# A two-layer perceiver block: another order in the routing tail, experts chosen by marking, and two crossed context blocks

**Profiler page.** One profiled execution on the slowest core, in us unless ns is written; L12 is line 12 of the kernel. 1 busy time (PEld: TensorE's weight loads), 2 busy tenths in 40 slices (PEclk: granted clock), 3 DMA queues, 4 the chain that ended last, 5 costly groups with the idle time before them and its releaser, 6 DMA issues. The chain is left out here.

```text
span 2308.7 us, 48152 instructions
## 1 busy us (share of the span) xinstructions
PE 2183.6 (95%) x19151; PEld 1640.5 (71%) x19151; DVE 1070.8 (46%) x2908; ACT 346.7 (15%) x807; POOL 249.5 (11%) x298
## 2 busy tenths in 40 slices
PE   7999999999689999999977999999999999999798
PEld 6788888888578888888855676676666766555443
DVE  4665335444534444444424445454454544465623
ACT  0000011111011111111101212122212212121110
POOL 0000000000034333344320000000000000001102
PEclk9999999999799999999998999999999999998799
DMA  7234420000269999999984321311203213400134
GB/s 267 89 97 151 112 89 11 18 9 19 101 209 330 329 328 332 332 334 326 328 274 143 105 87 36 105 66 48 92 31 105 86 37 146 173 11 29 44 126 151
DMA packets 84432, 329.23 MB, mean 143 GB/s; under 512 B 11039, under 2 KB 11807, under 8 KB 74992
## 3 DMA queue, kind: packets, MB, share of 16 engines
q1 hardware_dynamic: 65456, 284.15, 34.5%
q0 software_dynamic: 16576, 39.50, 6.9%
q10 hardware_dynamic: 2304, 4.20, 0.5%
HBM read 278.04 MB, written 51.18 MB: 143 GB/s over the span
## 5 line engine op out<-in xcount | busy, mean ns | idle before, releaser
L627 PEld LDWEIGHTS psum<-work,arena 128*128 128x128 f32 x3072 | 354.4, 193 | 31.7 <-issue 30.8
L627 PE MATMUL psum<-work,arena 128*128 128x128 f32 x3072 | 355.0, 276 | 1.4 <-ACT work L1692 1.4
L391 PEld LDWEIGHTS psum<-work,arena 128*128 128x128 f32 x2560 | 292.6, 194 | 8.6 <-issue 8.2
L391 PE MATMUL psum<-work,arena 128*128 128x128 f32 x2560 | 294.0, 277 | 3.4 <-DMA arena<-in_q 2.2
L1813 POOL TENSOR_TENSOR small<-small 128x1 f32<-128x1 f32 x136 | 72.1, 530 | 1997.3 <-issue 892.9
L702 PE MATMUL psum<-work,arena 128*128 128x257 f32 x1024 | 234.0, 382 | 0.8 <-DVE arena L1358 0.8
L1567 ACT COPY work<-psum 128x512 f32<-128x512 f32 (+1 forms) x214 | 112.8, 553 | 791.1 <-PE psum L302 711.8
L725 PE MATMUL psum<-work 128*128 128x512 f32 x512 | 225.7, 594 | 6.0 <-ACT work L1567 5.3
L397 PE MATMUL psum<-arena,work 128*128 128x512 f32 x448 | 209.8, 622 | 2.8 <-issue 2.2
L702 PEld LDWEIGHTS psum<-work,arena 128*128 128x128 f32 x1024 | 190.7, 191 | 28.1 <-issue 1.2
L635 PE MATMUL psum<-arena,work 128*128 128x512 f32 x384 | 180.3, 605 | 2.0 <-DVE work L1309 2.0
(11 more groups left out here) (211 smaller groups left out, 2182.0 us busy)
## 6 DMA issues: line engine op xcount, KB each, us to landing
arena<-in_experts SPq DMA_DIRECT2D x64, 2304.0 KB, 9.7
expert_rows<-work SPq DMA_DIRECT2D x8, 2304.0 KB, 9.1
work<-in_ctxT SPq DMA_DIRECT2D x32, 514.0 KB, 4.1
work<-in_ctx SPq DMA_DIRECT2D x32, 512.0 KB, 3.7
work<-in_ctx_tail SPq DMA_DIRECT2D x32, 450.0 KB, 3.4
arena<-in_experts SPq DMA_DIRECT2D x8, 1024.0 KB, 15.3
arena<-in_qkv SPq DMA_DIRECT2D x1, 6144.0 KB, 19.1
work<-expert_rows SPq DMA_DIRECT2D x21, 256.0 KB, 2.7
```

Source lines behind the costliest of these rows:

```text
L391: done = nc.tensor.matmul(to[:, n * P:(n + 1) * P], w[:, j, at:at + P], src[:, j * P:(j + 1) * P], start=(j == 0), stop=(j == KD - 1))
L627: done = nc.tensor.matmul(to[:, n * P:(n + 1) * P], w[:, at:at + P], xgT[e % 2][:, j * P:(j + 1) * P], start=(j == 0), stop=(j == KD - 1))
```

**Old kernel.**

- median of 3 runs: 2293.89 us (2293.4 to 2301.66)
- profiled execution: 2310.49 us, span 2308.7 us
- TensorE busy: 2183.6 us, 95%
- VectorE busy: 1070.8 us, 46%
- mean granted clock of TensorE: 0.972
- `attn0` output projection, tile 6, 32 matmuls (L456): 7.17 us
- cast, compare, sum, cast of the choice, tile 7 (L929 to L938): 626.06 to 628.42 us
- first gather of rows for an expert (L1820): issued at 634.97 us; median 3.3 us from issue to landing
- first `gate_up` matmul: 642.02 us
- experts' stage: 642 to 1193 us, 326 to 334 GB/s in most slices
- VectorE take of one context chunk (L1386): 746 ns mean

**Task.**

```python
# layer 0, experts: 64 experts, 8 for each token, at most 128 tokens for one expert
probs = softmax(x @ gate_w.T)                       # 1024 tokens x 64
topk_p, topk_i = top_k(probs, 8)
topk_p = topk_p / sum(topk_p)
pos = (running count of the tokens sent to the expert) - 1
y = (silu(rows @ w_gate) * (rows @ w_up)) @ w_down  # for each expert, on its rows
out[token] = sum over its 8 experts of topk_p * y   # rows with pos >= 128 dropped

# layer 1, cross-attention: 16 heads of 64
attn = softmax(q . k / 8)                           # over 257 context rows
out = (attn . v) @ Wo.T + bo
```

**Patch.** In `attn0`, the normalisation of tile 6 moves behind VectorE's take of tile 7's attention output, and the transposes, logits, choice and positions of tile 6 move behind the last output projection, into the functions that route tile 7. Tile 7's normalised rows get a buffer of their own, `xr_last`. The choice of 8 of 64 writes -1 over the eight largest probabilities (`match_replace`) and tests the sign, where it looked up indices and compared them with a table. In the experts the fourth pass of `slots_of` moves behind the first `gate_up`. In the cross-attention of layer 1, the last sequence of each tile computes the first context block of output chunks 0 and 1, then the second block of both.

```diff
# buffers: iota64, chosen, wrest and eq go; marked (64) and xr_last (512) come; TABLES0 is 4, not 5
# attention_pe, last tile of attn0
                 tile(turn=False, route=0)
-                turned_rows = turn_routed(pe, c)
                 values()
-                router_logits(pe, c, turned_rows)
                 project_out()
-                slot_positions(pe, c)
                 return
         def route_pe(pe, c):
             turned = turn_routed(pe, c)
+            router_logits(pe, c, turned)
+            turned = turn_routed(pe, c, xr_last)
+            slot_positions(pe, c)
             router_logits(pe, c, turned)
             slot_positions(pe, c)
# attention_dve, last tile of attn0
                 tile(TILES - 2, ln=False, route=TILES - 3)
+                take_out()
                 normalise_routed(dve, TILES - 2)
-                take_out()
-                take_router_logits(dve, c)
-                choose_slots(dve, c)
                 for half_ in range(2):
                     add_to_x(TILES - 1, half_)
                 dve.drain()
                 nc.vector.tensor_copy(step, step).then_inc(s_end["attn0"], 1)
-                normalise_routed(dve, TILES - 1)
-                note_slots(dve, c, TILES - 2)
+                normalise_last(dve)
                 return
         def route_dve(dve, c):
-            take_router_logits(dve, c)
-            choose_slots(dve, c)
-            note_slots(dve, c, TILES - 1)
+            for i in (TILES - 2, TILES - 1):
+                take_router_logits(dve, c)
+                choose_slots(dve, c)
+                note_slots(dve, c, i)
+        def normalise_last(dve):
+            layernorm(dve, TILES - 1, xr_last, s_xr)
# choose_slots
             nc.vector.max(ranked, prob)
             dve.drain()
-            nc.vector.max_index(chosen_u, ranked, prob)
+            nc.vector.match_replace(marked, ranked, prob, -1.0)
+            dve.drain()
+            nc.vector.tensor_single_scalar(selb, marked, 0.0, ALU.is_lt).then_inc(s_sel, 1)
+            nc.vector.tensor_single_scalar(sel, marked, 0.0, ALU.is_lt)
             nc.vector.tensor_reduce(rsum, ranked, AX.X, ALU.add)
             dve.drain()
-            nc.vector.tensor_copy(wrest[:, 0:TOPK], chosen_u)
             nc.vector.reciprocal(rinv, rsum)
             dve.drain()
-            eqv = eq.rearrange("p (r e) -> p r e", r=TOPK)
-            nc.vector.tensor_tensor(eqv, iota64.unsqueeze(1).broadcast_to([P, TOPK, EXPERTS]),
-                                    wrest[:, 0:TOPK].unsqueeze(2).broadcast_to([P, TOPK, EXPERTS]), ALU.is_equal)
-            dve.drain()
-            nc.vector.tensor_reduce(sel, eq.rearrange("p (r e) -> p e r", r=TOPK), AX.X, ALU.add)
-            dve.drain()
-            nc.vector.tensor_copy(selb, sel).then_inc(s_sel, 1)
# experts_pe
-            for e in range(4):
+            for e in range(3):
                 slots_of(e, 0)
             turn(0, 0)
             gate_up(0, 0)
+            slots_of(3, 0)
             turn(1, 0)
# cross_pe, called for the last sequence of each tile
+            def mix_last(turned):
...
+                wait(pe, s_tp_free, turned[0])
+                pair = [bank[PROJ + (c.proj.n + j) % 2] for j in range(2)]
+                for j in range(2):
+                    wait(pe, s_proj_free, c.proj.value(1 - j))
+                    product(pair[j], j, 0)
+                wait(pe, s_tp_free, turned[1])
+                for j in range(2):
+                    product(pair[j], j, 1).then_inc(s_proj, 1)
+                    c.proj.add()
+                for j in range(2, KD):
+                    def emit(to):
+                        product(to, j, 0)
+                        return product(to, j, 1)
+                    pe_project(pe, c, emit)
...
                 turn_weights(lambda: None if final else pe_turn_xn(pe, c, 1))
-                turned = c.tp.value()
-                mix(SEQS - 1, turned)
+                mix_last((c.tp.value(1), c.tp.value()))
# take_routed (ScalarE) takes the rows to store as an argument; route_act calls it for tiles 6 and 7
```

More of the change, by code:

```diff
@@ L160, in build @@
         csum, vrest, vrestT, vrw_part = carve(work, 13312, KD * B, HD // 4, 2 * P, P)
-        router0, iota64, tokens, tri, ones = carve(arena, 32768, KD * EXPERTS, EXPERTS, TILES * 3, P // 2, P // 2)
+        router0, tokens, tri, ones = carve(arena, 32768, KD * EXPERTS, TILES * 3, P // 2, P // 2)
         (posm,) = carve(work, 2 * D, TILES * EXPERTS)
@@ L167, in build @@
             work, 3 * D, TILES * CAP // 2, TILES * CAP // 2, D, D, D, D, INTER, INTER, INTER, D, D)
[L168 to L171, removed]
+        (logit, prob, sel, ranked, wsel, marked, selb, cumb, xr, xr_last, xrT) = carve(
+            arena, 29696, EXPERTS, EXPERTS, EXPERTS, TOPK, EXPERTS, EXPERTS, EXPERTS // 2, EXPERTS // 2, D, D, D)
         selb, cumb, slotinfo, tri, ones = (b.bitcast(BF16) for b in (selb, cumb, slotinfo, tri, ones))
@@ L316, in pe_turn_xn, with turn_routed @@
                 pe_project(pe, c, emit, banks)
-        def turn_routed(pe, c):
+        def turn_routed(pe, c, rows=xr):
             c.xr.add()
@@ L321, in turn_routed @@
             for part in range(2):
-                pe_transpose(pe, c, [xr[:, (part * 2 + j) * P:(part * 2 + j + 1) * P] for j in range(2)])
+                pe_transpose(pe, c, [rows[:, (part * 2 + j) * P:(part * 2 + j + 1) * P] for j in range(2)])
             return c.tp.value()
@@ L728, in mix, with product @@
                     pe_project(pe, c, emit)
+            def mix_last(turned):
+                b = SEQS - 1
+                c.ctxr[b % 2].add(16)
+                wait(pe, s_ctxr[b % 2], c.ctxr[b % 2].value())
+                def product(to, j, kc):
+                    at = kc * D + j * P
+                    return nc.tensor.matmul(to, ctxr[b % 2][:, at:at + P], pT1[:, kc * 4 * P:(kc + 1) * 4 * P],
+                                            start=(kc == 0), stop=(kc == 1))
+                wait(pe, s_tp_free, turned[0])
[12 more added lines that the diff above has]
+                    pe_project(pe, c, emit)
             def out_heads(half_):
@@ L1568, in act_take, with take_routed @@
             done.then_inc(s_tp_free, 1)
-        def take_routed(act, c, i):
+        def take_routed(act, c, i, rows=xr):
             c.xr.add()
             wait(act, s_xr, c.xr.value())
-            act.dma_start(xn_d[bass.ds(i * P, P), :], xr).then_inc(s_xn_d, 16)
+            act.dma_start(xn_d[bass.ds(i * P, P), :], rows).then_inc(s_xn_d, 16)
             act.dma_start(x_d[bass.ds(i * P, P), :], x[:, bass.ds(i * D, D)]).then_inc(s_x_d, 16)
@@ L1677, in attention_act @@
                 exps()
-                take_routed(act, c, TILES - 2)
                 return
@@ L1686, in route_act @@
         def route_act(act, c):
-            take_routed(act, c, TILES - 1)
+            take_routed(act, c, TILES - 2)
+            take_routed(act, c, TILES - 1, xr_last)
         def experts_act(act, c):
@@ L1764, in moe1_act @@
                     act_take(act, c, wT)
-        TABLES0, TABLES1 = 5, 9
+        TABLES0, TABLES1 = 4, 9
         @block.tensor
@@ L1929, in _ @@
             load(router0, "router0", KD, s_w["tables0"])
-            for to, name in ((iota64, "iota64"), (tokens, "tokens"), (tri, "tri"), (ones, "ones")):
+            for to, name in ((tokens, "tokens"), (tri, "tri"), (ones, "ones")):
                 sp.dma_start(to, t[name]).then_inc(s_w["tables0"], 16)
@@ L2088 @@
         "router0": transposed(a["L0_ffn_gate_w"]),
-        "iota64": np.tile(np.arange(EXPERTS, dtype=np.float32), (P, 1)),
         "iota128": np.tile(np.arange(CAP, dtype=np.float32), (P, 1)),
```

**Outcome.** Faster: a run takes 0.51% less time than it did.

| | before | after |
|---|---|---|
| median of 15 runs | 2298.06 us (2290.56 to 2303.01) | 2285.31 us (2280.94 to 2291.93) |
| profiled execution's span | 2308.7 us | 2289.8 us |
| TensorE busy | 2183.6 us | 2180.0 us |
| VectorE busy | 1070.8 us | 1056.9 us |
| mean granted clock of TensorE | 0.972 | 0.975 |

The ratio is 0.9949, 95% interval 0.9936 to 0.9961: 11.7 us of 2298, between 9.0 and 14.7. The medians themselves differ by 12.75 us.

The account below looks back on a forecast made before the run. It took a chain through TensorE, VectorE and ScalarE to bound the tail, and a nearly always busy TensorE the cross-attention. 9 + 1.8 + 3, near 14 us, gave 2280 us, 8 times in 10 between 2273 and 2288.

Parts of the forecast that it names:

- The routing of tile 6 behind the last projection: Tail before the experts: projection starts sooner, tile 6's routing joins tile 7's; slots noted by 621.9, not 630.9: 9 us saved.
- the case that was called likely: Last projection starts after some 3 us of gap, at full clock; last addition to x ends near 606.3, not 616.0.
- the case that the clock falls: Last projection of the tail: TensorE's clock falls all the same, and 6.5 us are saved instead of 9.
- Two routings in a row instead of one: Tail, after the last normalisation: routings of tiles 6 and 7 sum to 11.8 us, where one took 10.9.
- The first turn 1.8 us earlier, and all of it kept, as TensorE is full afterwards: Experts' start: without waiting for the fourth slot pass, the first turn starts 1.8 us earlier relative to the notes, kept.
- The crossed blocks: Cross-attention, each last sequence: 0.75 us copy wait goes, about 0.35 wait for VectorE comes; net 0.4, times eight, 3 us.
- The shorter choice in the other tiles is off the path: Routing of the other tiles: the shorter choice is off the path, as TensorE never waited for it there.
- The way to no gain: Experts' stage at some 330 GB/s, DMA engines 0.9 busy: if transfers set its end, earlier start is swallowed, 2295 us.

Follow-up runs that it names:

- the fourth kernel: The changed kernel with the choice of 8 of 64 by indices and a table comparison again, new order kept: 2284.50 us against 2296.65, ratio 0.9949.

**Why the prediction was right, and which of its terms were off.**

Forecast was 2280 us from 2293.89, 14 us less, in the range 2273 to 2288; measured was 2285.31, 12.75 us below the 2298.06 of the kernel before run beside it. Of the 5.3 us between forecast and measurement 4.2 are the kernel before, which was slower in this comparison. The main cause of the gain is the tail between layer 0's self-attention and its experts: its last projection started 4.29 us behind the positions of tile 5 instead of 11.67, and the tail fell from 62.13 us to 54.96 (61.62 and 62.14 in two more traces with the old tail, 54.53 with the new tail alone). The second cause is the crossed blocks, which took 4.0 us out of layer 1's cross-attention. With the crossing alone the kernel gained 4.8 us (1.8 to 7.6), with the tail alone 9.9 us (6.7 to 13.3). From the traces, 7.2 and 4.0 make 11.2 us; the ratio says 11.7, between 9.0 and 14.7.

The forecast's sum was 9 for the routing, 1.8 for the first turn and 3 for the crossing. The traces before and after give 6.5, 0.6 and 4.0. So the total came close in part by luck: two terms were too large and one too small.

*The routing of tile 6 behind the last projection: 9 us saved, 6.5 if the clock falls.* The mechanism was right, and the case that was called likely did not come. The forecast had the last addition to x end near 606.3 us instead of 616.0, with the projection likely at full clock. From tile 5's positions to that addition it took 14.49 us instead of 21.39, 6.9 us less, because the 32 matmuls of the projection took 10.16 us with the granted clock at 0.50, the 1.2 GHz level, in their first stretch, where 7.17 was reckoned. Up to the last slot note it was 6.5 us less (29.82 for 36.37), which is the forecast's figure for the case that the clock falls. Behind the same idle gap of about 2.66 us the projection took 10.16, 9.88, 8.86 and 7.17 us in four kernels that share this order; in the last the clock was 1.00 and that stretch took 11.52 us, 9.9 less than before, close to the forecast's 9.7. The old order is no fixed time either: in two traces of the kernel before, the same program, the projection took 9.68 and 8.28 us. So this step is not one time but a draw, and the prediction should have weighted it as one; by the means of the four traces and of three with the old order (21.39, 19.98, 21.42) that stretch gained 7.6 us. The Trainium skill, "TensorE: Matmul & The Clock Gate", Part 1, says that the gate follows how busy the array has recently been, and that the number of slow matmuls at such a ramp differs between runs of the same kernel. The two traces of the kernel before agree, with 9.68 and 8.28 us for the same 32 matmuls.

*Two routings in a row instead of one: 11.8 us for 10.9.* Right in kind, and 0.9 us too dear. From the end of the last normalisation to the end of the last slot note two routings took 10.9 us (616.84 to 627.74), as one had before (620.01 to 630.90). The marking pays for the second. With the choice by indices put back in the new order, the chain from the last addition to the last slot note took 18.66 us instead of 15.33: the marking saves 3.33 us there, 1.67 for each routing, where 1.6 was forecast. So of the 7.2 us that the tail lost, 3.3 are the marking's and 3.8 are the new order's, at the low clock, with the slot pass. The forecast's own parts, 606.3, 4 and 11.8, end at 622.1 and not at its 621.9, which is 8.8 us and not 9.

*The first turn 1.8 us earlier, and all of it kept, as TensorE is full afterwards.* This is the step that failed. The turn did come nearer to the end of the last note, 7.54 us instead of 9.26. But the stretch from the last slot note to the first down matmul was 25.76 us before and 25.14 after, 0.6 us less. With the fourth slot pass alone put back in front it was 25.65. Over four traces with the pass moved it took 24.56 to 25.14 us, mean 24.95, and over four with it in front 25.65 to 26.73, mean 25.99: about 1.0 us of the 1.7 was kept. Two things took the rest. The pass used to run in TensorE's idle time and now stands between full matmuls, where it takes 0.34 us. And the first 48 gate and up matmuls start earlier and ran longer, 7.75 us on the mean of four traces against 7.32. In the trace after they took 7.95 us, and TensorE had 0.68 of its clock on average over 637 to 645 us; with the pass put back in front they took 6.99 us and it had 0.82 over the 8 us from their start. The pass and the clock in the trace after:

```profile
644.95 0.34 PE L605 MATMUL psum<-work 128*128 128x6 bf16 x8
```

```profile
637.00:645.00 8.00, 7.84 (x51) 7.86 (x51) 0.00 (x0) 0.50 (x2) 0.96 (x1) 0.68 0.13 38
```

This second part is no firm figure, as two traces of the kernel before took 7.09 and 8.07 us for the same 48 matmuls. "TensorE is full" was true, but what it does in that time hung on its clock.

*The crossed blocks: the copy wait of 0.75 us goes, a wait of about 0.35 for VectorE comes, 3 us in eight tiles.* Right, and somewhat small. One tile went from 8.34 to 7.85 us, 0.49 less; the new wait shows as 7.49 us instead of 7.13 in the mix. Eight tiles give 3.9 us by that row. From the first mix of the stage to the last it took 692.6 to 692.7 us in all five traces of kernels with the crossed order and 696.6 to 696.7 in the three without it, 4.0 us less. Over the whole cross-attention the five took 771.7 to 774.4 us, mean 773.4, and the three 777.3 to 778.7, mean 778.2. The 0.8 us that this difference has more lie ahead of the first mix, in a stretch that took 62.3 to 65.2 us whatever the order.

*The shorter choice in the other tiles is off the path.* Nothing contradicts it. The start of the tail, with all earlier tiles behind it, lay at 594.2, 595.5, 596.4 and 598.4 us with the choice by indices and at 593.6, 595.5, 596.0 and 597.6 with marking; the scatter covers both.

*The way to no gain: transfers set the end of the experts.* It did not happen. While the experts ran, no wait of TensorE for their weights shows in any of the eight traces; the only waits for transfers, up to 5.1 us in one trace, were for gathered rows. From the first down matmul to the last row of six the experts took 542.1, 545.0 and 548.9 us with the old tail and 540.7 to 544.9 with the new one, so they did not grow by what the tail lost. And the gain showed in the total of the kernel with the tail alone.

The 18.9 us between the two profiled spans must not be taken for the gain. The tail gives 7.2 of them and the cross-attention 2.9. The stages ahead of the tail and the experts took 3.4 and 2.9 us more in the trace after, which is within the scatter: over all eight traces the tail started at 593.6 to 598.4 us and the experts took 540.7 to 548.9. And 14.6 us lay in layer 1's self-attention, which the change does not touch: it took 207.7 us in the first trace of the kernel before, 190.8 us in a second trace of the same kernel, and 190.3 to 193.3 us in all others. In the slow one TensorE stood idle 15 times for 0.4 to 0.5 us between small groups of score matmuls, which the other seven traces never show, and it had the lower clock for 46.6 us of the stage against 21.5 to 31.3 in the others. What makes these stalls come is open; no run here was made for it.

One thing that the traces leave open: with VectorE taking tile 7's output before it notes tile 5's slots, the gap before the projection was 1.34 us, the projection took 7.17 us and the kernel 2279.80 us (ratio 0.9930, 0.9907 to 0.9953). That the shorter gap keeps the clock is likely and not shown, since one of four runs with the longer gap kept it too; 1.3 us of that gain are sure, the other 3.0 may be luck of that trace.

**What to carry to other kernels.**

In a tail where several engines hand over to each other, cut the traces at rows that every variant has and compare the pieces; with the marking taken out, the total of the tail hid a loss of 3.3 us behind a gain of 3.0 in a piece that the edit did not touch. Work that is moved out of an idle stretch to let a start come earlier pays only in part: here about 1.0 us of 1.7, and one pair of traces alone would have said 0.5. And take a second trace of the unchanged kernel before a difference in a stage that the change leaves alone is explained.

**What the runs showed of the hardware.**

TensorE's granted clock can fall around a short gap. In the changed kernel's order 128 small value matmuls (1.5 us) and 2.66 us of idleness come between two full projections. In three of four kernels the clock then fell to 0.50, and the 32 projection matmuls behind the gap took 8.86 to 10.16 us instead of 7.17. Behind a gap of the same length in the fourth kernel they took 7.17. In one of the three, the kernel with the fourth slot pass put back in front of the first turn, the clock fell only when the projection had been running for a microsecond:

```profile
597.86 8.86 PE L454 MATMUL psum<-arena,work 128*128 128x256 f32 x32 [2.66 <-DVE work L1133]
```

```profile
597.86:598.86 1.00, 1.00 (x5) 0.90 (x6) 0.88 (x2) 0.00 (x0) 0.00 (x0) 1.00 0.00 0
599.00:602.00 3.00, 3.00 (x8) 2.38 (x8) 1.91 (x9) 0.00 (x0) 0.00 (x0) 0.50 0.00 0
```

Marking the eight largest with a replace is two short rows on VectorE, and with the sign test it is 0.87 us from the maximum to the choice:

```profile
618.36 0.23 DVE L949 MAX8 arena<-arena 128x8 f32<-128x64 f32 x1
618.66 0.09 DVE L951 MATCH_VALUE_LOAD arena<-arena 128x8 f32 x1
618.74 0.21 DVE L951 MATCH_REPLACE8 arena<-arena 128x64 f32<-128x64 f32 x1
619.03 0.20 DVE L953 TENSOR_SCALAR arena<-arena 128x64 bf16<-128x64 f32 x1
```

By indices, the same step took 3.1 us before (625.33 to 628.42), of which the comparison over 8 x 64 elements and its sum were 1.7 us (0.69 and 1.01). Up to the weighting of the choice, which follows in both, it is 1.35 us against 3.00, and this 1.65 us is what a routing gains. The Trainium skill, "VectorE: DVE Perf Modes", in the section on two Vector instructions with no wait between them, lists the value load and the replace as two instructions, and the rows agree, with 0.09 and 0.21 us.
